# Gathering edge rows once per 250 nodes, and weighing with the small operand held

## The diff under test

The edges of a unit, not of a group, are cut into chunks of 128, so that a chunk which holds edges of two groups is gathered once and visited twice. There are 1600 gathers and still 1875 visits. The ring has 32 slots, gathers go in fours, and GpSimd reports landed rows through a semaphore that ScalarE and then TensorE wait for. TensorE reads the slot of each visit from a table in SBUF into a register. In the weighing, the averaging matrix divided by the denominators (32 columns, 11 of them zero) becomes the operand that is held, and the exponentials stream; the four heads write four blocks of 32 partitions. ScalarE copies the result out of PSUM, and TensorE turns it. The prepare phase computes three more tables.

```diff
--- before.py
+++ after.py
@@ -48,7 +48,8 @@
 K1 = NU * CHUNKS
 RING1 = 25
 ACCS = 8
-G0, G1 = -(-K0 // P), -(-(K1 + 24) // P)
+CHUNKS_OF_ROWS = -(-(E // C1 + NU + 1) // 32) * 32
+G0, G1, G2 = -(-K0 // P), -(-(K1 + 24) // P), -(-CHUNKS_OF_ROWS // P)
 assert N == NU * UN and K1 >= E // C1 + NW
 GB0, GB1 = -(-(NQ + 1) // P), -(-(NW + 1) // P)
 
...
+                def visit_counts():
+
+                    product()
+                    link(v.tensor_copy(srow[:, 0:P * GB1], p_rows[:, 0:P * GB1]))
+                    link(v.tensor_tensor(by_unit(num_i), by_unit(srow), firsts(srow), ALU.subtract))
+                    link(v.tensor_scalar(shr_i[:, 0:NW], num_i[:, 0:NW], 7, None, ALU.logical_shift_right))
+                    link(v.scalar_tensor_tensor(by_unit(off), by_unit(shr_i), float(C1), firsts(srow),
+                                                ALU.mult, ALU.add))
+                    link(v.tensor_copy(tbeg[:, 0:NW], shr_i[:, 0:NW]))
+                    link(v.scalar_tensor_tensor(junk[:, 0:NW], srow[:, 1:NW + 1], -1.0, srow[:, 0:NW],
+                                                ALU.add, ALU.max))
+                    link(v.tensor_tensor(by_unit(num_i), by_unit(junk), firsts(srow), ALU.subtract))
+                    link(v.tensor_scalar(num_i[:, 0:NW], num_i[:, 0:NW], 7, None, ALU.logical_shift_right))
+                    link(v.scalar_tensor_tensor(tiles[:, 0:NW], num_i[:, 0:NW], 1.0, tbeg[:, 0:NW],
+                                                ALU.add, ALU.subtract))
...
+                def last_uses(k):
+
+                    link(v.tensor_scalar(junk[:, 0:NW], srow[:, 0:NW], past_f[:, k:k + 1], 0.0,
+                                         ALU.subtract, ALU.min))
+                    link(v.scalar_tensor_tensor(junk[:, 0:NW], tiles[:, 0:NW], -1.0, junk[:, 0:NW],
+                                                ALU.mult, ALU.max, accum_out=uses_f[:, k:k + 1]))
+
+                def chunk_lists():
+
+                    link(v.tensor_scalar(uses[:, :], uses_f[:, :], -1.0, float(K1), ALU.mult, ALU.min))
+                    link(v.tensor_tensor(chunk_f[:, :], chunk_f[:, :], step[:, 0:G1], ALU.add))
+                    link(v.tensor_scalar(chunk_f[:, :], chunk_f[:, :], float(CHUNKS_OF_ROWS - 1), None, ALU.min))
+                    link(v.tensor_copy(chunk_i[:, :], chunk_f[:, :]))
+                    link(v.tensor_scalar(chunk_i[:, :], chunk_i[:, :], 31, None, ALU.bitwise_and))
+                    link(v.tensor_copy(chunk_slot[:, :], chunk_i[:, :]))
+                    plan["chunk_lists"] = link(v.tensor_scalar(chunk_landed[:, :], chunk_f[:, :], 1.0, None, ALU.add))
...
+                        if L == 0:
+                            if g == 0:
+                                chunk_ranges()
+                            elif g == 1:
+                                chunk_offsets()
+                            elif g == 2:
+                                chunk_edges()
+                            elif g < 8:
+                                for k in range(3):
+                                    places(3 * (g - 3) + k)
+                            elif g == 8:
+                                first_of_rows()
+                            elif g < 13:
+                                last_uses(g - 9)
+                            else:
+                                chunk_lists()
...
-                for L in range(2):
-                    eng.wait_ge(dve.sem, plan["e0", L])
-                    for g in range(GK[L]):
-
-                        if g >= G0:
-                            eng.wait_ge(dve.sem, plan["read", 1, g - G0])
-                        elif L:
-                            eng.wait_ge(dve.sem, plan["read", 0, g])
-                        for k, name in enumerate(("src", "dst", ("edge_type_64", "edge_type_6")[L])):
-                            eng.indirect_dma_start(
-                                out=rows_i[:, g % G0, k, :], out_offset=None,
-                                in_=t.pads[name].rearrange("(r c) -> r c", c=1),
-                                in_offset=bass.IndirectOffsetOnAxis(ap=e0i[L][:, g:g + 1], axis=0),
-                            ).then_inc(rows_in[g % G0], 16)
+                def fetch(g, k, name, at):
+                    eng.indirect_dma_start(
+                        out=rows_i[:, g % G0, k, :], out_offset=None,
+                        in_=t.pads[name].rearrange("(r c) -> r c", c=1),
+                        in_offset=bass.IndirectOffsetOnAxis(ap=at[:, g:g + 1], axis=0),
+                    ).then_inc(rows_in[g % G0], 16)
+
+                eng.wait_ge(dve.sem, plan["e0", 0])
+                for g in range(G0):
+                    for k, name in enumerate(("src", "dst", "edge_type_64")):
+                        fetch(g, k, name, e0i[0])
+                eng.wait_ge(dve.sem, plan["e0", 1])
+                for g in range(G0):
+                    eng.wait_ge(dve.sem, plan["read", 0, g])
+                    fetch(g, 1, "dst", e0i[1])
+                    fetch(g, 2, "edge_type_6", e0i[1])
+                eng.wait_ge(dve.sem, plan["edge"])
+                for g in range(G2):
+                    fetch(g, 0, "src", edge_i)
+                    fetch(g, 3, "edge_type_6", edge_i)
+                for g in range(G0, G1):
+                    eng.wait_ge(dve.sem, plan["read", 1, g - G0])
+                    fetch(g, 1, "dst", e0i[1])
+                    fetch(g, 2, "edge_type_6", e0i[1])
                 eng.wait_ge(dve.sem, plan["rows_b"])
                 for k in range(2):
                     eng.dma_start(t.rows0[k, :].rearrange("(g p e) -> p g e", p=P, e=C0),
                                   rows_b[:, :, k, :]).then_inc(rows0_out, 16)
+                eng.wait_ge(dve.sem, plan["chunk_lists"])
+                for k, of in enumerate((chunk_slot, chunk_landed, uses)):
+                    eng.dma_start(t.tables1[7 + k].rearrange("o (k p) -> p (o k)", p=P), of[:, :],
+                                  allow_slow_non_contiguous=True).then_inc(tables_out, 16)
                 eng.wait_ge(dve.sem, plan["taken", 1, G1 - 1])
                 for k, of in enumerate((src1, row1, keep, need, ends, slot)):
                     rows = P if k < 3 else 1
...
-        BANKS, XR, OR, AR, IR = 3, 25, 15, 25, 75
-        src = s.sb("src", [P, G1 * P], I32)
+        BANKS, XR, OR, AR, IR = 3, 32, 15, 25, 75
+        src = s.sb("src", [P, G2 * P], I32)
         row = s.sb("row", [P, G1 * P])
         keep = s.sb("keep", [P, G1 * P])
-        need = s.sb("need", [1, G1 * P // 5], U16)
+        need = s.sb("need", [1, G1 * P // 5, 2], U16)
+        place = s.sb("place", [1, G1 * P], U16)
+        uses = s.sb("uses", [1, 4 * P], U16)
...
-        gd = [s.sb(f"gd{i}", [WR, H, WN]) for i in range(4)]
+        gd = [s.sb(f"gd{i}", [WR, H, 32]) for i in range(4)]
+        shr = s.sb("shr", [P, WR])
...
@@ -1702,20 +1841,33 @@
                 eng.wait_ge(made, 2)
                 eng.affine_select(member[:, :], member0[:, :], [[R6, WN]], ALU.is_ge, 0.0, base=R6 - 1,
                                   channel_multiplier=-1).then_inc(made, 1)
-
-                def gather(k, r, i, x):
-                    for c, q in chunks(k, r):
-                        if q % 5 == 0 and past(c, XR):
-                            eng.wait_ge(summed, c - XR + 5)
-                            eng.sem_inc(t.pool_on, 1)
-                        if q % 25 == 0:
-                            eng.wait_ge(idx_set, k * 3 + q // 25 + 1)
-                            eng.sem_inc(t.pool_on, 1)
+                for q in range(4):
+                    eng.memset(gd[q][:, :, :], 0.0).then_inc(gd_zero, 1)
+
+                def tell_landed(j):
+                    eng.wait_ge(x_in[j % (XR // 4)], j // (XR // 4) * 64 + 64)
+                    eng.sem_inc(landed, 4)
+
+                for j in range(CHUNKS_OF_ROWS // 4):
+                    n = j - XR // 4
+                    if n == 0:
+                        eng.wait_ge(tables_in, 16 * TABLES)
+                    if n >= 0:
+                        if n % 8 == 0:
+                            last_use = nc.values_load_multi_w_load_instructions(
+                                uses[0:1, n:n + 8], engines=[mybir.EngineType.Pool], min_val=1, max_val=K1,
+                                skip_runtime_bounds_check_because=why)[1]
+                        eng.wait_ge(summed, last_use[n % 8])
+                        eng.sem_inc(t.pool_on, 1)
+                    of = t.src_head if j < XR // 4 else src
+                    for g in range(4 * j, 4 * j + 4):
                         eng.indirect_dma_start(
-                            out=xg[:, q % XR, :], out_offset=None, in_=t.tx,
-                            in_offset=bass.IndirectOffsetOnAxis(ap=idx[:, q % IR:q % IR + 1], axis=0),
-                        ).then_inc(x_in[q // 5 % (XR // 5)], 16)
-                each(eng, gather)
+                            out=xg[:, g % XR, :], out_offset=None, in_=t.tx,
```

(127 more changed lines are left out.)

41 lines of the change are left out of this document (32 added, 9 removed).

## What the kernel has to compute

```python
transformed = einsum('ni,rio->rno', x, W) + b[:, None, :]       # 6 relations, 256 wide
msgs = transformed[edge_types, src]                              # one row for each edge
agg  = zeros((6, 6250, 256)).at[edge_types, dst].add(msgs)       # relation sums
s    = transpose(agg, (1, 0, 2))                                 # node, relation, 256
q, k, v = split(s @ in_proj_w.T + in_proj_b, 3)                  # 4 heads of 64
probs = softmax(einsum('nrhd,nshd->nhrs', q, k) / 8)
attn  = einsum('nhrs,nshd->nrhd', probs, v)
out   = ((attn @ attn_out_w.T + attn_out_b).mean(axis=1) + x) @ proj_w.T + proj_b
x     = layernorm(x + out)
```

## Baseline

| what | before |
|---|---|
| median of 3 runs | 5439.93 us |
| range of the runs | 5434.5 to 5444.2 us |
| the profiled execution's own time | 5443.98 us |
| its span | 5442.0 us |
| PE busy | 4905.4 us (90%) |
| DVE busy | 3967.8 us (73%) |
| ACT busy | 2659.9 us (49%) |
| POOL busy | 3700.3 us (68%) |
| DMA moved | 1060.80 MB, 195 GB/s |

### Profiler output for the unedited kernel

One profiled execution on the slowest core, in us unless ns is written; L12 is line 12 of the kernel. 1 busy time (PEld: TensorE's weight loads), 2 busy tenths in 40 slices (PEclk: granted clock), 3 DMA queues, 4 the chain that ended last, 5 costly groups with the idle time before them and its releaser, 6 DMA issues. The chain is left out here.

```text
span 5442.0 us, 141756 instructions
## 1 busy us (share of the span) xinstructions
PE 4905.4 (90%) x41508; PEld 3848.0 (71%) x41508; DVE 3967.8 (73%) x12028; ACT 2659.9 (49%) x8941; POOL 3700.3 (68%) x3947
## 2 busy tenths in 40 slices
PE   8869888889898898977997799999999999999998
PEld 4468787878787787866453577777777777777775
DVE  6358888888888888866775577777777777777772
ACT  5546666666666666644220144444444444444444
POOL 4267777777777777764444777777777777777760
PEclk9989999999999999988998799999999999999998
DMA  7688888888888888887565555555555555555540
GB/s 207 187 247 254 250 250 249 250 253 251 248 251 250 252 250 249 248 201 134 200 225 172 146 165 155 164 161 159 168 152 168 158 165 156 165 161 161 161 123 29
DMA packets 571907, 1060.80 MB, mean 195 GB/s; under 512 B 86848, under 2 KB 349076, under 8 KB 571528
## 3 DMA queue, kind: packets, MB, share of 16 engines
q0 software_dynamic: 234800, 718.26, 46.8%
q1 hardware_dynamic: 208718, 190.84, 11.2%
q10 hardware_dynamic: 128074, 148.80, 9.4%
HBM read 918.56 MB, written 142.21 MB: 195 GB/s over the span
## 5 line engine op out<-in xcount | busy, mean ns | idle before, releaser
L1714 POOL DMA_INDIRECT rm_xg<-tx_rows,rm_idx x1875 | 1783.7, 951 | 571.4 <-issue 532.4
L803 POOL DMA_INDIRECT at_kv<-kv_rows,at_idx x1760 | 1673.4, 951 | 622.4 <-issue 499.4
L2072 DVE SCALAR_TENSOR_TENSOR rm_acc<-rm_acc,rm_kp,rm_pa 126x256 f32<-126x256 f32 x1875 | 898.7, 479 | 452.4 <-PE rm_pa L1745 351.8
L1745 PE MATMUL rm_pa<-rm_xg,rm_oh 128*126 128x256 f32 x3750 | 1058.1, 407 | 117.7 <-DVE rm_acc L2072 49.5
L1745 PEld LDWEIGHTS rm_pa<-rm_xg,rm_oh 128*126 128x126 f32 x3750 | 673.9, 194 | 385.3 <-issue 174.8
L911 PE MATMUL at_p_s<-at_hot,at_own 128*64 128x128 f32 x7040 | 738.8, 289 | 16.6 <-ACT at_own L980 15.9
L899 PE MATMUL at_p_k<-g_ident,at_kv 128*128 128x128 f32 x3520 | 485.3, 282 | 281.6 <-DMA at_kv<-kv_rows,at_idx 240.6
L914 PE MATMUL at_p_s<-at_kt,at_own 128*64 128x128 f32 x7040 | 714.8, 282 | 0.0
L1079 DVE SCALAR_TENSOR_TENSOR at_acc<-at_acc,at_fac,at_p_o 128x129 f32<-128x129 f32 x1760 | 612.4, 348 | 90.2 <-ACT at_fac L993 40.5
L980 ACT ACTIVATE at_own<-at_rec 128x256 f32 x1760 | 585.7, 407 | 126.4 <-issue 110.5
L987 ACT ACTIVATE at_ex<-at_p_s,at_ntop 128x128 f32<-128x128 f32 x1760 | 501.9, 368 | 291.5 <-DVE at_ntop L1061 290.0
(11 more groups left out here) (261 smaller groups left out, 7021.1 us busy)
## 6 DMA issues: line engine op xcount, KB each, us to landing
at_row<-rows ACTq DMA_DIRECT2D x440, 128.0 KB
agg_rows<-rm_acc SPq DMA_DIRECT2D x300, 126.0 KB
rm_st<-agg_rows ACTq DMA_DIRECT2D x75, 504.0 KB
rm_srow<-agg_rows ACTq DMA_DIRECT2D x75, 504.0 KB
tx_rows<-up_tx SPq DMA_DIRECT2D x49, 768.0 KB, 3.6
rm_xg<-tx_rows,rm_idx POOLq DMA_INDIRECT x1875
at_kv<-kv_rows,at_idx POOLq DMA_INDIRECT x1760
sums<-at_acc SPq DMA_DIRECT2D x196, 64.5 KB
```

Source lines behind the costliest of these rows:

```text
L803: eng.indirect_dma_start(out=kv[j][:, c, 16:16 + KV], out_offset=None, in_=t.kv, in_offset=bass.IndirectOffsetOnAxis(ap=idx[:, o:o + 1], a ...
L1714: eng.indirect_dma_start(out=xg[:, q % XR, :], out_offset=None, in_=t.tx, in_offset=bass.IndirectOffsetOnAxis(ap=idx[:, q % IR:q % IR + 1] ...
L1745: eng.matmul(p_a[q % BANKS][0:WR, 0:D], oh[:, q % OR, :], xg[:, q % XR, :], start=True, stop=True).then_inc(summed, 1)
L2072: v_.scalar_tensor_tensor(acc[:, q % AR, :], acc[:, (q - 1) % AR, :], kp[0:WR, q % AR:q % AR + 1], p_a[q % BANKS][0:WR, 0:D], ALU.mult, AL ...
```

## A guess before measuring

TensorE was taken to set the pace, GpSimd only in the first 20 turns. Terms of minus 22, minus 15, plus 75, plus 20 and plus 12 gave plus 70 us, some 25 absorbed: 5485 us, range 5350 to 5600.

## Measured

Change in run time: +4.3%.

The changed kernel takes 5671.95 us (median of 8 runs, 5668.27 to 5678.6) against 5440.49 us before (8 runs): a ratio of 1.0427, with a 95% interval of 1.0416 to 1.0439. It is 231 us slower.

A forecast was written before the change was run, and what follows sets the result against it.

The forecast's parts named there:

- The register work on TensorE: Slots read at each turn and an address worked out per visit: 0.2 to 0.4 us lost a turn, plus 75 us.
- GpSimd off the path: In the stage after the first 20 turns TensorE sets the pace, so 15% fewer gathers bring perhaps 10 to 20 us.
- The first 20 turns: GpSimd is the slower engine there; 125 visits need about 107 gathers at 1.25 us each, minus 22 us.
- The weighing: Eight products a turn on TensorE, from 0.79 to 0.55-0.8 us, turning adds about 0.12 us: 0 in sum.
- The wait for ScalarE's copy: TensorE's turning must wait for a copy that ScalarE does behind the four exponentials: plus 20 us.
- What VectorE was to absorb: Stretches bound by VectorE absorb some 25 us of the summed plus 70 us.
- The prepare phase: 11 more loads and some 60 dependent VectorE operations, partly hidden, in a phase of 180 us: plus 12 us.

## Looking back

### Why the prediction was wrong

The prediction said 5485 us, 45 us slower, in a range that ended at 5600. The kernel took 5671.95, 231 us slower. The direction was right. The size was wrong, by 186 us, and one term was short by 185. Smaller misses on both sides largely cancel.

**The main cause.** TensorE reads the slots of 6 or 7 visits from SBUF at the head of each turn, and stands idle until they are there: 260.3 us over the whole trace of the changed kernel, 0.93 us in each of the 280 attention turns that have a read. With the same reads moved behind the long products for queries and keys, and nothing else altered, the kernel took 5412.9 us, 259 us less. With such reads put on the kernel before, used as the addresses of its sums, and nothing else changed, it took 5600.6 us, 164 us more than the kernel before beside it. So the reads are enough to slow the kernel, and taking them from the head of the turn is enough to undo it.

**The term that failed.** The register work on TensorE was put at 0.2 to 0.4 us a turn, 75 us in sum. It measured 260.3 us. It was sized by the idle time that ScalarE shows before the copies that follow its own read, about 0.3 us. That read fetches one entry. The one on TensorE fetches 6 or 7 at once, and the trace of the kernel before held the price of such a read, on SyncE, which reads the ends of six groups in one instruction (minimum, median, maximum in ns):

```profile
L1681 SPq TENSOR_LOAD <-rm_ends x50: 1437/1582/3958, 2950.1 to 5099.4; - x50
```

1.58 us at the median, as on TensorE after the change. 280 of them make about 440 us as a bound, and what is left is to ask how much of one is hidden. What hides it is the work that TensorE has in hand when the read begins. At the head of a turn of the changed kernel that was 0.83 us at the median, and less than 0.65 us in 109 of the 280 turns; there the value rows' loads had waited for a copy of ScalarE, and TensorE's queue could not run ahead. Behind four products of 0.42 us each, all of the read was hidden. With the slots held as 32-bit words, reads of both lengths stood in one kernel: behind those of less than 1.0 us TensorE was idle for 0.14 us on average, behind those of 1.44 to 1.50 us for 0.73 us. So the idle time follows the length of the read.

The Trainium skill, page "Runtime: NRT & Kernel Launch", section "Instruction fetch mechanics", gives register loads about 200 ns for each register, on a page that speaks of loads from HBM. Taken over to these loads from SBUF, 6 or 7 entries would be an estimate of 1.2 to 1.4 us. The trace agrees roughly for the 16-bit entries of this kernel: 1.58 us for 6 or 7, with a minimum of 1.45. It does not agree for 32-bit entries that begin at a multiple of four: six of them took 0.83 us.

**GpSimd off the path.** The prediction said that TensorE sets the pace of the stage, so that fewer gathers bring only 10 to 20 us. Half of that held. With shared gathers, the reads hidden behind the long products and the weighing of before, the 300 turns took 35 us less, with 16.0 us of idle time for reads still in them. With the new weighing alone, on the kernel before, they took 1.5 us more: between 3400 and 5300 us the sums waited 33.6 us for rows, where they had waited 10.5, and the turning waited 19.2 us. Both engines set the pace of the kernel before. Its trace shows it: between 3200 and 5300 us GpSimd's gathers and their issue (1578.1 and 470.6 us) fill 98% of the stretch, and TensorE is busy 97% of it.

**The first 20 turns.** Minus 22 us was expected from 18 fewer gathers, and 9.3 us came. GpSimd now reports landed rows only after it has issued the next four gathers, and in its timeline it stood 3.05 and 5.44 us before the ninth and the thirteenth gather, waiting for landings. That was read from the trace, not tested alone.

**The weighing.** Eight products were put at 0.55 to 0.8 us with the small matrix held. They take 0.35 us on the chain, and 0.46 with the turning (0.11 us), where the old weighing took 0.79: on the chain of waits a gain of 0.33 us a turn, about 100 us in 300 turns. The passes of the exponentials overlap: four heads write four separate blocks of 32 partitions, and eight instructions with 126 columns each end in the time of about three, by the 0.105 us that four times as many columns take in 0.42. The Trainium skill, page "TensorEngine Tiling (Array Packing)", section "Key Properties", says that different tiles can run their weight loads and products in parallel; the trace agrees that they overlap, and no run tested the blocks apart from the held width. In time the gain is only 20 us, by two runs with shared gathers and hidden reads that differ in the weighing alone, 5412.9 and 5430.96 us, and nothing without shared gathers. Most of it went into two costs that the prediction did not have at this size. The long products for queries and keys hold the chain for 1.89 us behind the new weighing, where they held it for 1.69 behind sums, and the turning waits 45.1 us once the reads are hidden. The chain of the kernel before, and then of the changed kernel:

```profile
4000.84 1.69 PE rm_pq L1757 x4
...
4203.92 1.89 PE rm_pq L1922 x4
```

**The wait for ScalarE's copy.** Put at 20 us; the turning waited 18.0 us over the whole trace, 16.3 of it for that copy. The number came out, but by luck in part, for the idle time in front of the mask products leaves ScalarE time for the copy. With 260.3 us of that idle time the turning waited 18.0 us, with 216.7 us (the slots as 32-bit words) 24.0, and with 27.8 us (the reads behind the long products) 45.1, of which 42.1 for the copy.

**What VectorE was to absorb.** 25 us were taken off for stretches bound by VectorE. Something of this kind was absorbed. With the reads alone, on the kernel before, the sums waited 21.5 us between 3400 and 5300 us where they had waited 50.2, nearly all of it for VectorE. But the two mask products behind each read, started on an idle engine, held the chain for 0.42 us instead of 0.21, about 59 us in 280 turns, a cost that the prediction put at nothing. The two cancel, so that the stage of 300 turns grew by 162.7 us for 161.6 us of idle time.

**The prepare phase.** Put at 12 us; the second layer starts 33.2 us later. The index loads for the first chunks of the second layer now come in two parts, the second of them behind 14 of the 15 destination loads, and the tables are stored at 276.1 us instead of 230.2. A likely reason is that 12 us priced the issue of 11 more loads, and not that the first complete set of rows comes later. The stage was read in the traces, and no run isolated it.

### What to carry to other kernels

A read from SBUF into a register is an instruction with a duration, some 0.24 us for each 16-bit entry here, and what stands behind it in the engine's queue has to wait. Price it by the line of such a read with the same number and width of entries, which the trace shows in the queue of whichever engine has one, and take off the work that the engine has in hand when it begins. Put it behind work that lasts longer than it does: the same reads cost 259 us at the head of a turn and next to nothing behind four long products. Where two engines are both over 95% busy, what one change is worth depends on the other: here relieving TensorE alone gained nothing, and was worth 20 us once GpSimd had fewer gathers. Test the two changes together before one of them is dropped. And an experiment that adds a cost has to use what it reads, or, as here, the compiled program may not contain it.

### What the runs showed of the hardware

- A register read's duration grows with its entries: the read of one 16-bit entry on ScalarE took 0.44 us in the kernel before (median of 296), of two 0.65 us in the changed kernel, of 6 or 7 on TensorE 1.58 us, of eight on GpSimd 1.82 us (medians). On TensorE six took 1.46 us and seven 1.69.
- A read of 32-bit entries depends on where it begins. On TensorE six entries took 0.83 us at the median from an entry whose number is a multiple of four, and 1.47 to 1.54 us from any other. SyncE's reads of six 32-bit entries alternate in step with that, 25 of 0.72 us and 25 of 1.28 us in the kernel before; eight took ScalarE 0.56 us in the attention of the first layer. 16-bit entries showed no such difference. Why was not tested.
- A register read in TensorE's queue does not wait for the array: it begins while earlier products still run. The next product started 0.06 us after its end at the median of 280 turns, and the first pair of products on the idle engine held the chain for 0.42 us instead of 0.21.
- Sums whose row address comes from a register ran no slower: 396 ns the instruction in the changed kernel, 407 before.
- Products with 32 held columns into four partition blocks ran at 0.04 us an instruction (0.35 us for eight) with 126 streaming columns, where eight with 126 held and 21 streaming took 0.79 us.
